# The prologue of a fused attention and expert kernel: contexts and keys ahead of the set-up, and stacked operands fetched by 8 DMAs a half step

### Which function is being tuned?

```python
x = x + xattn(layernorm(x), ctx)      # 16 heads of 8: softmax(q k^T / sqrt(8)) v, Wo, then layer norm, gamma, beta
x = x + attn(layernorm(x))            # one causal head of 128
x = x + ffn(layernorm(x))             # one shared expert and the best 2 of 8, silu, 128 -> 512 -> 128

# in xattn, and this is what the change is about:
qh = heads(q @ Wq.T + bq);  kh = heads(ctx @ Wk.T + bk);  vh = heads(ctx @ Wv.T + bv)
attn = softmax(einsum('bhsd,bhtd->bhst', qh, kh) * 8 ** -0.5)
```

### What does the change do?

On PE, ACT, DVE and POOL a `prologue` runs ahead of the loop, which now begins at step -1. It makes the queries and keys of half 0 and then the whole set-up, which thus stands ahead of step -1 in the place of behind it. The contexts of half 0 are the first DMA of ACT's queue in the place of the sixth of SP's; they are transposed and multiplied in banks that are free then (`CTX0`, `K0`). DVE clears only half of `Qs` first.

`write_parts` sends the keys before the queries, writes both key copies alike (high and low part), and the queries in two copies, one with its parts exchanged, with 3 DMAs in the place of 1. With that a sequence's 32 rows lie in one regular order, so that the stack takes 4 DMAs for `Ks` and 4 for `Qs`, each of 32 rows, in the same pieces of 256 and 128 bytes; the keys go first. For half 0 the four query DMAs are issued by ACT, at the end of its prologue, and counted on a semaphore of their own.

```diff
-FIRST = -3
+FIRST = -1
@@ tables, banks
+        q_rows = nc.dram_tensor("q_rows", (2, HEADS, HL, HD, HL, CB * S), F16).ap()
+        CTX0, K0 = bank[5], bank[3]
@@ helpers
+        def stack_keys(eng, r):
+            k_from = k_rows[r].rearrange("h x i a (b k) -> b (x i a) h k", b=CB)
+            for b in range(CB):
+                eng.dma_start(Ks[r][ROWS_B * b:ROWS_B * (b + 1), :, :], k_from[b]).then_inc(stacked, 16)
+        def stack_queries(eng, r, done):
+            q_from = q_rows[r].rearrange("h x i a (b q) -> b (x i a) h q", b=CB)
+            for b in range(CB):
+                eng.dma_start(Qs[r][ROWS_B * b:ROWS_B * (b + 1), :, b, :], q_from[b]).then_inc(done, 16)
@@ SP, write_parts and stack
-                sp.wait_ge(ev["q"], h + 1)
-                sp.dma_start(q_rows[r], q_parts[:, :, :]).then_inc(q_written, 16)
                 sp.wait_ge(ev["k"], h + 1)
+                for copy in range(HL):
+                    sp.dma_start(k_rows[r, :, copy].rearrange("h i a c -> h i (a c)"),
+                                 k_parts[:, :, :].rearrange("p a c -> p (a c)")).then_inc(k_written, 16)
+                sp.wait_ge(ev["q"], h + 1)
+                sp.dma_start(q_rows[r, :, 0].rearrange("h i a c -> h i (a c)"),
+                             q_parts[:, :, :].rearrange("p a c -> p (a c)")).then_inc(q_written, 16)
                 for part in range(HL):
-                    sp.dma_start(k_rows[r, part],
-                                 k_parts[:, part:part + 1, :].broadcast_to([P, HL, CB * SK])).then_inc(k_written, 16)
+                    sp.dma_start(q_rows[r, :, 1, :, part], q_parts[:, 1 - part, :]).then_inc(q_written, 16)
...
+                stack_keys(sp, r)
+                if h > 0:
+                    if h < 2:
+                        sp.wait_ge(zeroed, h + 1)
+                    sp.wait_ge(q_written, 48 * h + 48)
+                    stack_queries(sp, r, stacked)
...
-            load_ctx(0, 0)
-            sp.wait_ge(rows_in, 16 * len(ROWS))
@@ ACT
+            act.dma_start(ctx_in[:, 0, :, :], ctx_v[:, 0:CB, :]).then_inc(ctx_loaded, 16)
...
+            def prologue():
+                evacuate("ctxT", 0, cT[0][:, :], CTX0[:, :])
...
+                act.activation(k_parts[:, 0, :], K0[:, :], ACT.Identity, bias=col("xbk")).then_inc(k_hi_ready, 1)
+                act.wait_ge(mm["q"], 1)
+                act.activation(q_parts[:, 0, :], XB["q"][:, 0:2 * P], ACT.Identity, bias=col("xbq")).then_inc(q_hi_ready, 1)
...
+                act.wait_ge(zeroed, 1)
+                act.wait_ge(q_written, 48)
+                stack_queries(act, 0, first_queries)
@@ PE, at the first M
-                            pe.wait_ge(stacked, 16 * 2 * HL * CB * (hm + 1))
...
+                                pe.wait_ge(stacked, 16 * CB)
+                                pe.wait_ge(first_queries, 16 * CB)
```

More of the change, by code:

```diff
@@ L276, in perceiver @@
         q_written, k_written, stacked = sem("q_written"), sem("k_written"), sem("stacked")
+        first_queries = sem("first_queries")
         zeroed = sem("zeroed")
@@ L315, in half_cols, with most_steps @@
             return slice(2 * P * h, 2 * P * (h + 1)) if isinstance(h, int) else bass.ds(h * (2 * P), 2 * P)
-        def most_steps(eng, step, setup):
+        def most_steps(eng, step, prologue, setup):
+            prologue()
             for h in range(FIRST, 4):
@@ L387, in write_parts @@
             def write_parts(h, r):
+                sp.wait_ge(ev["k"], h + 1)
+                for copy in range(HL):
+                    sp.dma_start(k_rows[r, :, copy].rearrange("h i a c -> h i (a c)"),
+                                 k_parts[:, :, :].rearrange("p a c -> p (a c)")).then_inc(k_written, 16)
                 sp.wait_ge(ev["q"], h + 1)
-                sp.dma_start(q_rows[r], q_parts[:, :, :]).then_inc(q_written, 16)
-                sp.wait_ge(ev["k"], h + 1)
+                sp.dma_start(q_rows[r, :, 0].rearrange("h i a c -> h i (a c)"),
+                             q_parts[:, :, :].rearrange("p a c -> p (a c)")).then_inc(q_written, 16)
                 for part in range(HL):
-                    sp.dma_start(k_rows[r, part],
-                                 k_parts[:, part:part + 1, :].broadcast_to([P, HL, CB * SK])).then_inc(k_written, 16)
+                    sp.dma_start(q_rows[r, :, 1, :, part], q_parts[:, 1 - part, :]).then_inc(q_written, 16)
             def stack(h, r):
-                sp.wait_ge(q_written, 16 * h + 16)
                 sp.wait_ge(k_written, 32 * h + 32)
                 need(sp, t_done, UNITS * (h - 1))
[L401 to L409, removed]
+                stack_keys(sp, r)
[4 more added lines that the diff above has]
+                    stack_queries(sp, r, stacked)
             def load_ctx(h, r):
@@ L575, in step @@
                         send_next()
-            def setup():
+            def prologue():
+                root("x", 0)
+                root("x", 1)
                 for r in range(2):
@@ L602, in setup @@
                 pool.tensor_copy(fills[:, :], fills_i[:, :]).then_inc(consts_pool, 1)
+            def setup():
                 pool.wait_ge(setup_dve, 2)
             pool.wait_ge(consts_pool, 7)
-            most_steps(pool, step, setup)
+            most_steps(pool, step, prologue, setup)
             step(HALVES + 2, 0)
@@ L637, in _, with prologue @@
             act.activation(exp_mark[:, :], eps2[:, 0:1], ACT.Exp)
[L638 to L644, removed]
+            def prologue():
+                evacuate("ctxT", 0, cT[0][:, :], CTX0[:, :])
+                act.wait_ge(setup_pe, 1)
+                act.activation(WT[:, 0:4, :], T_ps[0][:, :], ACT.Copy).then_inc(setup_ev, 1)
+                act.wait_ge(setup_pe, 2)
+                act.activation(vec[:, :], T_ps[1][:, 0:len(ROWS) + E], ACT.Copy).then_inc(setup_ev, 1)
+                evacuate("xnT", 0, xnT_sb[:, :], XB["xnT"][:, 0:2 * P])
+                act.wait_ge(setup_ev, 2)
+                act.wait_ge(mm["k"], 1)
+                act.activation(k_parts[:, 0, :], K0[:, :], ACT.Identity, bias=col("xbk")).then_inc(k_hi_ready, 1)
+                act.wait_ge(mm["q"], 1)
+                act.activation(q_parts[:, 0, :], XB["q"][:, 0:2 * P], ACT.Identity, bias=col("xbq")).then_inc(q_hi_ready, 1)
                 act.wait_ge(setup_pe, 3)
@@ L648, in setup @@
                 act.activation(bcast[:, :, :], T_ps[1][:, :], ACT.Copy).then_inc(setup_ev, 1)
+                act.wait_ge(zeroed, 1)
+                act.wait_ge(q_written, 48)
+                stack_queries(act, 0, first_queries)
+            def setup():
+                pass
             def col(name):
@@ L750, in routed @@
                         unit(i * (LB * BU) + N0 + b * BU + q, b * BU + q)
-            most_steps(act, step, setup)
+            most_steps(act, step, prologue, setup)
             for n in range(EARLY * CH):
@@ L768, in _, with prologue @@
         def _(dve):
[L769 to L776, removed]
-                dve.wait_ge(setup_ev, 2)
+            dve.memset(Qs[0][:, :, :, :], 0.0).then_inc(zeroed, 1)
+            def prologue():
+                dve.wait_ge(x_in, 16)
+                statistics("x", 0, x_all[:, two_tiles(0), :])
+                dve.wait_ge(consts_pool, 4)
+                dve.tensor_scalar(neg_ident[:, :], ident[:, :], -1.0, None, ALU.mult).then_inc(setup_dve, 1)
+                normalise("x", 0, x_all[:, two_tiles(0), :], xn)
+                dve.memset(Qs[1][:, :, :, :], 0.0).then_inc(zeroed, 1)
+                dve.memset(busy[:, :], 0.0).then_inc(zeroed, 1)
+                dve.wait_ge(setup_ev, 2)
+                dve.wait_ge(k_hi_ready, 1)
+                dve.scalar_tensor_tensor(k_parts[:, 1, :], K0[:, :], vec[:, 1:2], k_parts[:, 0, :],
+                                         ALU.add, ALU.subtract).then_inc(ev["k"], 1)
+                dve.wait_ge(q_hi_ready, 1)
+                dve.scalar_tensor_tensor(q_parts[:, 1, :], XB["q"][:, 0:2 * P], vec[:, 0:1], q_parts[:, 0, :],
+                                         ALU.add, ALU.subtract).then_inc(ev["q"], 1)
+                dve.wait_ge(x_in, 32)
+                statistics("x", 1, x_all[:, two_tiles(1), :])
+                dve.wait_ge(mm["xnT"], 1)
+                normalise("x", 1, x_all[:, two_tiles(1), :], xn)
                 dve.tensor_scalar(gate_hi[:, :], gateT, WSCALE, None, ALU.mult).then_inc(gate_split, 1)
@@ L786, in setup @@
                 dve.tensor_copy(WT[:, MATS.index("aWv"), :], PV_ps[0][:, 2 * D:3 * D]).then_inc(setup_dve, 1)
+            def setup():
+                dve.wait_ge(consts_pool, CONSTS)
             def statistics(n, h, src):
@@ L1037, in shared_before @@
                         shared_out(n // CH - 1)
-            most_steps(dve, step, setup)
+            most_steps(dve, step, prologue, setup)
             shared_before(0, EARLY * CH)
@@ L1099, in _, with prologue @@
         def _(pe):
[L1101 to L1107, removed]
-            nv = len(ROWS)
```

(32 more changed lines are left out.)

5 lines of the change are left out of this document (2 added, 3 removed).

### What did one profiled run look like?

How to read it: one execution, slowest core, us unless ns; L and a number is a source line. 1 busy time by engine, 2 the same in 40 slices (tenths; PEclk the granted TensorE clock), 3 DMA queues, 4 the chain that set the end, 5 groups by cost and what they waited for, 6 DMA issues and landing times.

```text
span 630.3 us, 18405 instructions
## 1 busy us (share of the span) xinstructions
PE 480.9 (76%) x5739; PEld 397.0 (63%) x5770; DVE 469.6 (74%) x1417; ACT 400.5 (64%) x767; POOL 336.7 (53%) x486
## 2 busy tenths in 40 slices
PE   4488788777878787867867766467589999999960
PEld 1277677666766676655756655454358888888840
DVE  3258998999898999985988886665566666666644
ACT  2247777766776676652756654347659888888840
POOL 2213544355345534525688786755041888878842
PEclk9999998999898989985999996877879999999995
DMA  3463443434354357332653611452133444444249
GB/s 100 99 136 80 118 107 94 94 91 115 101 98 96 91 80 126 87 58 62 95 128 93 144 32 27 131 155 84 27 104 53 91 92 85 93 73 90 46 124 277
DMA packets 166703, 61.09 MB, mean 97 GB/s; under 512 B 116547, under 2 KB 163415, under 8 KB 166628
## 3 DMA queue, kind: packets, MB, share of 16 engines
q1 hardware_dynamic: 161968, 51.65, 37.0%
q0 software_dynamic: 4640, 8.48, 4.8%
q10 hardware_dynamic: 20, 0.01, 0.0%
HBM read 28.40 MB, written 23.28 MB: 82 GB/s over the span
## 4 chain that ended last, share of the span: by engine, by line
PE 35%; DVE 24%; issue 18%; POOL 11%; ACT 4%; DMA 3%; SPq 2%; DVEq 1%; POOLq 0%; ACTq 0%
PE bank L1311 9%; PE bank L1324 7%; DVE p_lo L356 4%; DVE O_tok L887 3%; PE bank L1160 3%; POOL listed L537 2%; POOL results L617 2%; DVE st L794 2%; POOL rstd L526 2%; DVE m_bf L902 2%; PE bank L1288 2%; PE bank L1151 2%; PE bank L1250 1%; PE bank L1255 1%; PE bank L1269 1%
## 5 line engine op out<-in xcount | busy, mean ns | idle before, releaser
L680 ACT ACTIVATE p<-bank 128x512 f32<-128x512 f32 x128 | 76.2, 595 | 58.6 <-PE bank L1255 25.8
L991 DVE TENSOR_TENSOR h_lo<-h,h_hi 128x512 f16<-128x512 f32 x112 | 77.4, 693 | 44.2 <-ACT h_hi L745 43.9
L902 DVE TENSOR_REDUCE m_bf<-bank 128x4 bf16<-128x512 f32 x128 | 86.9, 679 | 21.3 <-PE bank L1269 19.9
L1324 PE MATMUL bank<-W_hi,h_hi 128*128 (+1 forms) x448 | 83.3, 222 | 13.6 <-DVE h_lo L991 13.6
L617 POOL DMA_INDIRECT results<-y_sb,row_info x80 | 79.2, 991 | 19.4 <-issue 17.6
L356 POOL TENSOR_TENSOR p_lo<-p,p_hi 128x512 f16<-128x512 f32 x48 | 56.8, 1182 | 56.2 <-ACT p_hi L685 56.0
L537 POOL DMA_INDIRECT listed<-rows_of,row_no x64 | 64.9, 1014 | 40.0 <-DVE row_no L875 24.1
L685 ACT ACTIVATE p_hi<-p 128x512 f16<-128x512 f32 x128 | 80.6, 630 | 5.5
L1324 PE MATMUL bank<-W_lo,h_hi 128*128 (+1 forms) x448 | 82.9, 222 | 0.0
L1324 PE MATMUL bank<-W_hi,h_lo 128*128 (+1 forms) x448 | 82.8, 222 | 0.0
L742 ACT ACTIVATE h<-bank 128x512 f32<-128x512 f32 x112 | 66.8, 597 | 24.9 <-PE bank L1311 19.3
(11 more groups left out here) (198 smaller groups left out, 1361.9 us busy)
## 6 DMA issues: line engine op xcount, KB each, us to landing
k_rows<-k_parts SPq DMA_DIRECT2D x32, 256.0 KB, 2.7
Ks<-k_rows SPq DMA_DIRECT2D x128, 64.0 KB
ctx_in<-in_ctx SPq DMA_DIRECT2D x16, 256.0 KB, 3.3
Qs<-q_rows SPq DMA_DIRECT2D x128, 32.0 KB
w_in<-in_L_ffn_experts_w SPq DMA_DIRECT2D x16, 256.0 KB, 3.5
yt<-results SPq DMA_DIRECT2D x16, 256.0 KB, 5.2
x_all<-in_x SPq DMA_DIRECT2D x16, 128.0 KB, 2.6
q_rows<-q_parts SPq DMA_DIRECT2D x16, 128.0 KB, 2.4
```

Of the source, the lines that this page charges most:

```text
L680: act.activation(p32[:, s % 2, :], T_ps[s % 2][:, :], ACT.Exp, scale=XSCALE).then_inc(exp_done, 1)
L902: dve.tensor_reduce(m_bf[:, slot, :], M_ps[s % 2][:, :].rearrange("p (n k) -> p n k", k=SK), AX.X, ALU.max).then_inc(max_done, 1)
L991: dve.tensor_tensor(h_lo[k % RING][:, :], h32[k % RING][:, :], h_hi[k % RING][:, :], ALU.subtract).then_inc(hlo_done, 1)
L1324: last = pe.matmul(y[:, t * D:t * D + D], hh[k % RING][:, cols], ww[:, w(c)], start=(first and c == 0 and t == 0 and m == 0), stop=(end an ...
```

### How long did it take before?

| | |
|---|---|
| median of 3 runs | 630.18 us (629.41 to 631.2) |
| profiled execution: its time, its span | 632.08 us, 630.3 us |
| busy: PE, DVE, ACT, POOL | 480.9, 469.6, 400.5, 336.7 us |
| stretch before step 0 | 0 to 38.5 us |

### What was expected?

It took a chain of waits before step 0, no engine, as the bound; the first unit moves from 38.91 to 28.65 us, so 630.18 - 10.2 = 620.0 us, with a range of 617 to 624.5 (618 to 622 for the forecast alone).

### Faster or slower?

Run time went down by 1.6%.

The changed kernel took 621.15 us (median of 4 runs, 618.98 to 624.24) against 630.69 us (median of 4, 629.41 to 631.51): a ratio of 0.984 with a 95% interval of 0.980 to 0.988, 9.5 us less. In a second series it was 0.987 (0.982 to 0.992). The forecast was 10.2 us less, 620.0. Ratios leave out slow executions, those over 1.5% above the fastest of the same kernel; medians hold all.

What follows compares the result with a forecast made beforehand.

Steps and rivals of the forecast that it cites:

- The frame: Before step 0 a chain of waits bounds; later steps move as a block with the first unit, 10.2 us sooner.
- One of the prediction's own signs of being wrong: From first unit to end, the stretch differs from 591.4 us by more than 1.5.
- The other two signs: PE waits for `stacked` in any half; something other than ACT's wait stands on the chain between 12 and 18 us.
- Path 1: Before the first unit: half 0's keys and queries, then ACT free at 18.1 us; first unit at 28.65, 10.2 less.
- ACT's wait is what is late next: In the prologue, ACT waits for written queries to issue four fetches, holding half 1's first evacuation; costs 1.8 us.
- path 3: Set-up and half 1's token transposes end at 16.3 us, hidden 1.8 before ACT is free; otherwise first unit at 26.85.
- Path 2: First stack lands at 19.7 and 21.0 us, 5.5 to spare before M; far end, paced by pieces, 25.9, still in time.
- The steady stacks at no cost: In later half steps, 16 issues become 8, some 4 us less of SP, for which nobody waited.
- A: Rival: ACT's queue is slow at the four query fetches, delaying step -1; 623.2 us, chance 0.17.
- B: Rival: PE's clock rises early, in the prologue, giving 1.4 to 3 us more; 617.8 us, chance 0.13.
- C: Rival: the gain isn't kept, as something later that doesn't hang on the first unit takes over; 629.5 us, chance 0.06.
- D: Rival: slower, as bursts of 32-row fetches land late for M of each half's first unit; 634 us, chance 0.04.

Runs made afterwards that it cites:

- the delay: The changed kernel with 16 copies of 128x512 that compute nothing on ACT behind its four query fetches: 0.999 of the kernel before, median 630.7 us.
- fillers: The version with all fetches on SP's queue plus 14 matmuls that compute nothing in PE's gaps: 0.979 of the kernel before, median 618.5 us.

### Why was the prediction right?

**The frame.** The time is set by when the first unit starts, and what follows moves as a block. This is borne out to within 2 or 3 us: 10.45 us at the first unit and 9.5 us in the whole for the change; 10.7 and 8 to 10 for the delay. In nine of the ten profiles the values of half 3 begin 44.6 to 46.0 us behind the first unit (45.4 before, 45.9 after), the tenth being that of the old stack under the new prologue.

One of the prediction's own signs of being wrong did come, though. The stretch from the first unit to the end was to stay at 591.4 us to within 1.5, and it was 588.7, and 588.8 in the second profile. The rows just named put these 2.7 us behind the first steps. The sign was tighter than single executions are: over the ten profiles the stretch runs from 583.1 us (the delay) to 593.7 (the old stack under the new prologue). So the block is shown by the first steps and by the medians, and not to the microsecond. The other two signs did not come: PE waits on no fetch in any half, and between 12 and 18 us the chain holds ACT's wait alone, with what it waits for.

**Path 1** was forecast to put the first unit at 28.65 and put it at 28.46. Term by term: contexts seen by PE at 4.25 (forecast 4.4), bias rows at 6.73 (6.8), keys out of PE at 9.44 (9.95), key parts ready at 11.1 (11.45), ACT free at 17.9 (18.1). Three terms were off, and that they nearly cancelled is luck. The key parts came 0.35 us sooner: the tokens' transposes began 0.15 sooner, and the keys' matmul began 0.21 before they ended. The last query write landed after 2.06 us and not 2.4. Against these, a query write took 0.61 us to issue and not 0.34 to 0.50: SP's row of the changed kernel for line 408 (ns min/median/max) stands against line 390's in the earlier trace rows:

```profile
L408 SPq DMA_DIRECT2D q_rows<-q_parts x16: 597/606/1777, 12.4 to 324.8; - x16
```

**ACT's wait is what is late next**: shown by taking it away, which gave 3.4 us. Its size was put at 1.8, from path 3 ending at 16.3. In that profile path 3 ended at 15.0. Part of the set-up ran at the higher clock and ended at 12.85, and PE then idled 1.75 us until DVE had normalised half 1's tokens: a term that path 3 lacks, and what bounds it once the set-up is quick. In the second profile of the same version all of the set-up ran at the lower clock, the tokens were transposed right behind it at 15.43 to 16.07, and the first unit came at 26.63, 2.05 us before the changed kernel's 28.68. So at the first unit the price lies between 2.0 and 3.6 us, with PE's clock. The trace agrees with the rule of the Trainium skill that the prediction cited (DMA: Bandwidth & Descriptors, Issuing engines are not separate DMA queues): ACT's fetches saved nothing but issue time. With all fetches on SP the DMA engines were busy with the stack until about 22.4 us, in the changed kernel until about 21.6. What they cost is the issuer's own work.

**Path 3, the set-up hidden**: shown. In the changed kernel it ended at 13.4, well before ACT was free; in the version without ACT's wait, put back behind step -1, it cost 2.3 to 3.9 us at the first unit and 2.5 to 4.0 in the whole.

**Path 2, the stack**: in time, as forecast, and for another reason than the one taken. I chose issues as the pace since the DMA engines were 41% busy before. The DMA view of the changed kernel, 14 to 23 us in 40 slices (tenths of the 16 engines; packets of the stretch), shows them full from about 16 to 21.4 us:

```profile
DMA  9966572059999979999999999999999997200000
...
DMA packets 5507, 1.52 MB, mean 169 GB/s; under 512 B 4319, under 2 KB 5470, under 8 KB 5506
```

So the DMA engines set the pace once 8 DMAs ask for the pieces: the 4096 of the stack, with 384 KB of the next tokens and contexts among them, took some 5.3 us, not the 11.1 of the far end nor the 4 of the issues alone. How much of it is the pieces' own isn't shown. ACT's fetches landed 4.4 us after issue in the median (3.7 to 5.2), not 3.42, the last near 21.5 where 21.0 was forecast. M came at 26.24, so nothing hung on it; in the version with all fetches on SP, M came at 22.8, still without a wait, and with fillers it waited 0.47 us.

**The steady stacks at no cost** held for the changed kernel, whose steps wait for no fetch. As a statement on the edit it was too narrow: by the medians of one series the stack's part of the change is worth 5.8 us by itself, the prologue's 9.2 (with no fetch by ACT), both 9.8, because ACT's wait and the old stack's landing lie side by side. Only with the fetches on SP do they add up further, to 13.2. Each of these has an interval of 4 to 7 us. The order of the writes, also taken at no cost, held ACT for 2.98 us under the old prologue.

**The rivals.** A: ACT's issues took 0.34 to 0.56, no long one among them. B: the clock did rise in the prologue, line 1178 took 0.71 us, and it was low again at 18.52 (line 1206: 1.19), behind PE's idle of 3.91 us; the first unit was not sooner for it. C and D: no step waits on a fetch, and the stretch behind the first unit is no longer than before.

### What carries over to other kernels?

When a chain of waits at the front is shortened, work out the next two or three paths to the same instruction: here the set-up or half 1's tokens lay 2 to 3 us behind the wait on ACT, and the DMA of the stack some 5, and two edits worth 5.8 and 9.2 us alone gave 9.8 together. Don't let an engine that computes wait for a DMA so that it can issue the next one, when an idle queue can. Move the set-up to where the first data are still on their way.

### What did the runs show of the hardware?

The granted clock of the first stretch doesn't tell the level: before, it reads 1.00 for 38.5 us in which matmuls run at half their later pace; the changed kernel's stretch from 0 to 29 us reads 0.76, with rows at both levels. In this stretch the durations of equal shapes tell.

The same program at the front ran its set-up at the lower clock in one profile (line 1173: 1.22 us) and partly at the higher in another, 1.6 us of difference at the first unit. And one kernel's executions spread with the granted clock: ten of the delayed version from 624.2 us at 0.917 to 632.8 us at 0.897. Differences of 1 or 2 us between kernels need many executions, whatever one profile shows.

One place of that spread can be seen. Near the end of step 0 PE idles 2.1 us for DVE in all ten profiles. Behind this equal idle four equal matmuls (line 1223 of the changed kernel) took 0.61 us in three of them (the kernel before, the first with all fetches on SP, the delay) and 0.71 to 1.06 in the other seven. From half 1's values to half 2's it is 15.9 us in those three, 17.2 to 17.3 in six of the seven, and 19.7 in that of the old stack under the new prologue. What decides it isn't shown.
